# A selective scan laid out as 16 states by 8 channels per tile, with VectorE finishing 8 of 48 steps itself

### What does this kernel compute?

```python
# 48 states n, 128 channels d, position l; u, delta, Bm, Cm come from projections
dA = jnp.einsum('bld,dn->bldn', delta, A)
dB_u = jnp.einsum('bld,bld,bln->bldn', delta, u, Bm)
shifted = jnp.pad(dA[:, 1:], ((0, 0), (1, 1), (0, 0), (0, 0)))[:, 1:]
dA_cumsum = jnp.exp(jnp.cumsum(shifted[:, ::-1], axis=1))[:, ::-1]
xs = jnp.cumsum(dB_u * dA_cumsum, axis=1) / (dA_cumsum + 1e-12)
y = jnp.einsum('bldn,bln->bld', xs, Cm) + u * D
```

### What does the change do?

A step no longer holds one state for 128 channels but 16 states (partition p holds state p // 8 of a third) for 8 channels (p % 8): 16 groups of channels times 3 thirds of the states are again 48 steps. B and C in this layout (`Bt`, `Ct`) are the same for all groups of channels and are loaded once for a block; `delta` and `dsum` are loaded for each group of channels. ScalarE's queue writes the four arrays to DRAM scratch, and SyncE reads them back with each row repeated over partitions. TensorE replicates `du` (`pulled`) once in three steps and sums over the 16 states as it adds up (`folded`). The products behind the scan are no longer `q = (m+1)*C`, `z = q*xs` but `w = xs*C` and `m*w`, both on GpSimd, and TensorE adds both to the sum. In the 8 steps of `BOTH`, VectorE does `(m+1)*xs` and the product with C itself, and TensorE adds one array. The bf16 splits are gone, the token embedding is moved from VectorE to TensorE (16 matmuls in place of 4 transposes in a block), part of the last position's work changes engines, and the tables of places are other ones.

```diff
+BOTH = (5, 11, 17, 23, 29, 35, 41, 47)
...
+            def tile_loads(b, p, g):
+
+                k = g % 2
+                sp.dma_start(delta_t[:, k, :], delta_d[p, g * DR:(g + 1) * DR, :].unsqueeze(0)
+                             .to_broadcast([GR, DR, T])).then_inc(s[f"delta_in{k}"], 16)
+                sp.dma_start(dsum_t[:, k, :], dsum_d[p, g * DR:(g + 1) * DR, :].unsqueeze(0)
+                             .to_broadcast([GR, DR, T])).then_inc(s[f"dsum_in{k}"], 16)
+
+            def bc_load(p, k):
+
+                g, first = k // 2, k % 2 * DST
+                to = (Bt, Ct)[k % 2]
+                sp.dma_start(to[:, p, g, :], bc_d[p, first + g * GR:first + (g + 1) * GR, :].unsqueeze(1)
+                             .to_broadcast([GR, DR, T])).then_inc(s["bc_in"], 16)
...
# GpSimd
-                    N, p = i * DST + n, n % NX
-                    pool.wait_ge(s["x_done"], N + 1 + NBUF)
-                    pool.wait_ge(s["q_done"], N + 1 + NBUF)
-                    pool.wait_ge(s["y_added"], N + 1)
-                    pool.tensor_tensor(z[:, p, :], q[:, p, :], xs[:, p, :], ALU.mult).then_inc(s["z_done"], 1)
...
+                    if on_pool(n):
+                        pool.wait_ge(s["x_done"], N + 1)
+                        at_least(pool, "w_added", N - n + same_slot(n) + 1)
+                        at_least(pool, "z_done", pool_count(i, same_slot(n)))
+                        pool.tensor_tensor(img(wz[:, p, :], GRID), img(xs[:, p, :], GRID), head(Ct[:, ip, n % NG, :]),
+                                           ALU.mult).then_inc(s["w_done"], 1)
...
+                    if on_pool(n):
+                        pool.wait_ge(s["m_ready"], N + 1)
+                        pool.wait_ge(s["w_done"], pool_count(i, n))
+                        pool.tensor_tensor(m[:, n % 3, :], m[:, n % 3, :], wz[:, p, :], ALU.mult)\
+                            .then_inc(s["z_done"], 1)
...
# VectorE
-                    dve.wait_ge(s["B_ready"], N + 1)
-                    dve.wait_ge(s["z_done"], N + 1)
-                    dve.wait_ge(s["x_kept"], N + 1)
-                    dve.tensor_tensor(xs[:, px, :].rearrange("p (e l) -> p e l", l=GRID),
-                                      psB.rearrange("p b (e l) -> p (b e) l", l=GRID), head(du[:, ip, :]), ALU.mult)\
+                    if n % NG == 0:
+                        dve.wait_ge(s["du_set"], i * ND + n // NG + 1)
+                    if on_pool(n - 1):
+                        at_least(dve, "x_done", N)
+                    else:
+                        at_least(dve, "once_done", both_count(i, n - 1))
+                    dve.tensor_tensor(img(flat(psX), GRID), img(flat(psDU), GRID), head(Bt[:, ip, n % NG, :]), ALU.mult)\
                         .then_inc(s["dBu_done"], 1)
-                    side_work_at(3 * n, 0, work, i, ip, pre, post)
-                    dve.wait_ge(s["m_ready"], N + 1)
-                    dve.wait_ge(s["C_ready"], N + 1)
-                    dve.scalar_tensor_tensor(q[:, px, :], m[:, p, :], 1.0, psC.rearrange("p b c -> p (b c)"),
-                                             ALU.add, ALU.mult).then_inc(s["q_done"], 1)
-                    side_work_at(3 * n + 1, 0, work, i, ip, pre, post)
+                    side_work_at(3 * n, work, i, ip, pre, post)
+                    if on_pool(n):
+                        at_least(dve, "w_done", pool_count(i, same_slot(n)))
+                        at_least(dve, "x_kept", pool_count(i, same_slot(n)))
                     dve.wait_ge(s["a_ready"], N + 1)
                     dve.wait_ge(s["dBu_done"], N + 1)
-                    dve.tensor_tensor_scan(xs[:, px, :], a[:, p, :, :].rearrange("p e l -> p (e l)"), xs[:, px, :], 0.0,
-                                           ALU.mult, ALU.add).then_inc(s["x_done"], 1)
-                    side_work_at(3 * n + 2, 0, work, i, ip, pre, post)
+                    to = xs[:, p, :] if on_pool(n) else flat(psX)
+                    dve.tensor_tensor_scan(to, a[:, p, :, :].rearrange("p e l -> p (e l)"), flat(psX), 0.0, ALU.mult,
+                                           ALU.add).then_inc(s["x_done"], 1)
+                    side_work_at(3 * n + 1, work, i, ip, pre, post)
+                    if not on_pool(n):
+                        dve.wait_ge(s["x_done"], N + 1)
+                        dve.tensor_scalar(x_end[:, ip, n, :], flat(psX)[:, GRID - 1::GRID], 2.0, None, ALU.mult)\
+                            .then_inc(s["end_done"], 1)
+                        dve.wait_ge(s["m_ready"], N + 1)
+                        dve.wait_ge(s["end_done"], both_count(i, n))
+                        dve.scalar_tensor_tensor(flat(psX), m[:, n % 3, :], 1.0, flat(psX), ALU.add, ALU.mult)\
+                            .then_inc(s["v_done"], 1)
+                        dve.wait_ge(s["v_done"], both_count(i, n))
+                        dve.tensor_tensor(img(m[:, n % 3, :], GRID), img(flat(psX), GRID), head(Ct[:, ip, n % NG, :]),
+                                          ALU.mult).then_inc(s["once_done"], 1)
+                    side_work_at(3 * n + 2, work, i, ip, pre, post)
...
# TensorE
+            def pulled(o, g, src):
+
+                rows = slice(g // 4 * 32, g // 4 * 32 + 32)
+                return mm(o, w("pull")[rows, g % 4 * 128:(g % 4 + 1) * 128], src[rows])
+
+            def folded(g):
+
+                return w("fold")[:, 120 - g * DR:248 - g * DR]
...
+            def add_up(n, rhs):
                 for c in range(2):
...
+                    last = mm(psY[:, c, :], folded(n % DST // NG), rhs[:, c * BANK:(c + 1) * BANK], start=False, stop=False)
+                return last
+
+            def add_w(i, n):
+                if on_pool(n):
+                    pe.wait_ge(s["w_done"], pool_count(i, n))
+                else:
+                    pe.wait_ge(s["once_done"], both_count(i, n))
+                add_up(n, wz[:, n % 2, :] if on_pool(n) else m[:, n % 3, :]).then_inc(s["w_added"], 1)
+
+            def add_z(i, n):
+                if on_pool(n):
+                    pe.wait_ge(s["z_done"], pool_count(i, n))
+                    add_up(n, m[:, n % 3, :]).then_inc(s["z_added"], 1)
...
+                for n in range(DST):
+                    N = i * DST + n
+                    if n % NG == 0:
+                        at_least(pe, "dBu_done", N)
                         for c in range(2):
-                            add_up(N0 - n, (DST - n) % NX, c)
...
+                            last = pulled(psDU[:, c, :], n // NG, head(du[:, ip, :])[:, c * HI:(c + 1) * HI, :])
+                        last.then_inc(s["du_set"], 1)
+                    side_work_at(3 * n, work, i, ip, pre, post)
+                    if n >= 3 or post:
+                        add_z(i, n - 3)
+                    side_work_at(3 * n + 1, work, i, ip, pre, post)
...
+                    if n >= 2 or post:
+                        add_w(i, n - 2)
+                    side_work_at(3 * n + 2, work, i, ip, pre, post)
```

More of the change, by code:

```diff
@@ L48 @@
 NG, GR = 3, 16
+ND, DR = DIN // 8, 8
 BANK = 512
@@ L150, in build @@
         u_last = sb("u_last", [128, 2, BI])
+        delta_last = sb("delta_last", [128, 2, 4, BI])
+        du_twice = sb("du_twice", [128, 2, 4, BI])
+        Bt = sb("Bt", [128, 2, NG, T])
+        Ct = sb("Ct", [128, 2, NG, T])
+        delta_t = sb("delta_t", [128, 2, T])
+        dsum_t = sb("dsum_t", [128, 2, T])
         a = sb("a", [128, 2, BI, GRID])
[L153 to L156, removed]
+        m = sb("m", [128, 3, TM])
+        xs = sb("xs", [128, 2, TM])
+        wz = sb("wz", [128, 2, TM])
         x_end = sb("x_end", [128, 2, DST, BI])
@@ L165, in build @@
         hx = sb("hx", [128, TH])
[L166 to L170, removed]
-        ln_y = ln_sq
-        bias, bias_rest = ln_c[0:96, 0:BANK], ln_sq[0:64, 0:BANK]
-        comb3 = sb("comb3", [L, BI, 3, NE], BF16)
-        combT3 = sb("combT3", [3 * NE, T], BF16)
+        ln = sb("ln", [128, 3 * TH])
+        ln_c, ln_sq, ln_r = (ln[:, k * TH:(k + 1) * TH] for k in range(3))
+        ln_y = ln_sq
+        outT = ln[0:L, 0:2 * BANK].rearrange("p (e h c) -> p e h c", e=HI, h=2)
+        bias, bias_rest = ln[0:96, 0:BANK], ln[0:64, TH:TH + BANK]
+        bc_d = nc.dram_tensor("bc_scratch", (2, 2 * DST, T), F32, kind="Internal").ap()
+        delta_d = nc.dram_tensor("delta_scratch", (2, DIN, T), F32, kind="Internal").ap()
+        dsum_d = nc.dram_tensor("dsum_scratch", (2, DIN, T), F32, kind="Internal").ap()
         used = {"pre": 0, "post": 0}
@@ L231, in last_of, with flat, seen, seen_both @@
             return t2d.rearrange("p (e l) -> p e l", l=L)[:, :, GRID]
-        def over_n(t2d):
-            return t2d.unsqueeze(1).to_broadcast([128, DST, BI])
-        names = """packed_in x_in consts_set prepped mask_sel_ready tok_mean tokw_ready A_exp tok_step h_turned h_ready
+        def flat(two_banks):
+            return two_banks.rearrange("p b c -> p (b c)")
+        def seen(n):
```

(132 more changed lines are left out.)

382 lines of the change are left out of this document (150 added, 232 removed).

### Where does the old version spend its time?

One profiled execution on the slowest core, in us unless ns is written; L12 is line 12 of the kernel. 1 busy time (PEld: TensorE's weight loads), 2 busy tenths in 40 slices (PEclk: granted clock), 3 DMA queues, 4 the chain that ended last, 5 costly groups with the idle time before them and its releaser, 6 DMA issues.

```text
span 2616.4 us, 22383 instructions
## 1 busy us (share of the span) xinstructions
PE 1910.8 (73%) x7084; PEld 847.4 (32%) x7084; DVE 2256.6 (86%) x1652; ACT 1492.2 (57%) x1950; POOL 1345.5 (51%) x614
## 2 busy tenths in 40 slices
PE   4576777687776787777876876868777678778764
PEld 2232223242332423333332422324233242224242
DVE  2599999999899988999999898898889998999812
ACT  3584547566475655655565654856547565457513
POOL 0558554943467434763549435484346843554310
PEclk9598888897898887888888878879779888889865
DMA  1000000000000000000000000000000000000000
GB/s 68 17 0 1 0 1 17 0 1 1 21 1 0 1 6 17 0 1 1 5 16 1 1 0 6 17 1 1 1 5 1 0 1 5 1 0 1 5 1 4
DMA packets 17397, 14.44 MB, mean 6 GB/s; under 512 B 8816, under 2 KB 17008, under 8 KB 17136
## 3 DMA queue, kind: packets, MB, share of 16 engines
q1 hardware_dynamic: 17264, 12.84, 1.6%
HBM read 10.71 MB, written 2.13 MB: 5 GB/s over the span
## 4 chain that ended last, share of the span: by engine, by line
DVE 36%; issue 29%; PE 19%; ACT 10%; POOL 5%; DVEq 1%; DMA 0%; POOLq 0%; SPq 0%; ACTq 0%
PE ps L925 19%; DVE xs L914 16%; DVE xs L903 8%; DVE q L909 3%; ACT a L632 2%; POOL z L428 2%; POOL room L379 2%; DVE room L703 1%; DVE room L778 1%; ACT m L636 1%; ACT L459 1%; ACT ln_r L461 1%; ACT room L539 1%; DVE room L861 1%; DVE room L871 1%
## 5 line engine op out<-in xcount | busy, mean ns | idle before, releaser
L428 POOL TENSOR_TENSOR z<-q,xs 128x1024 f32<-128x1024 f32 x384 | 944.8, 2461 | 966.5 <-DVE xs L914 799.4
L914 DVE TENSOR_TENSOR_SCAN xs<-a,xs 128x1024 f32<-128x1024 f32 x384 | 1047.3, 2727 | 0.2
L925 PE MATMUL ps<-z,half_ident 128*128 128x512 f32 x1536 | 897.6, 703 | 13.2 <-POOL z L428 13.2
L925 PE MATMUL ps<-stack,sel 96*128 96x512 bf16 (+1 forms) x2304 | 526.6, 354 | 299.3 <-DVE xs L903 207.9
L903 DVE TENSOR_TENSOR xs<-ps,du 128x1024 f32<-128x1024 f32 x384 | 462.5, 1204 | 86.8 <-PE ps L925 81.0
L636 ACT ACTIVATE m<-dsum,eps_col,Ahalf 128x1024 f32<-128x1024 f32 x384 | 472.2, 1230 | 0.6
L909 DVE SCALAR_TENSOR_TENSOR q<-m,ps 128x1024 f32<-128x1024 f32 x384 | 463.4, 1207 | 0.3
L632 ACT ACTIVATE a<-delta,Aneg 128x1008 f32<-128x1008 f32 x384 | 430.6, 1121 | 0.1
L925 PEld LDWEIGHTS ps<-z,half_ident 128*128 128x128 f32 x1536 | 326.2, 222 | 282.4 <-issue 221.1
L615 ACT ACTIVATE x_end<-xs 128x16 f32<-128x16 f32 x384 | 86.1, 224 | 562.9 <-DVE xs L914 562.3
L925 PEld LDWEIGHTS ps<-stack,sel 96*128 96x128 bf16 x2304 | 150.3, 103 | 717.2 <-DVE xs L903 349.0
(11 more groups left out here) (152 smaller groups left out, 1528.8 us busy)
## 6 DMA issues: line engine op xcount, KB each, us to landing
xin<-x_dram SPq DMA_DIRECT2D x16, 512.0 KB, 4.5
out_dram<-outT SPq DMA_DIRECT2D x16, 130.0 KB
pack<-packed_dram SPq DMA_DIRECT2D x1, 1276.5 KB, 6.0
room<-packed_dram SPq DMA_DIRECT2D x1, 992.0 KB, 7.9
```

Source lines behind the costliest of these rows:

```text
L428: pool.tensor_tensor(z[:, p, :], q[:, p, :], xs[:, p, :], ALU.mult).then_inc(s["z_done"], 1)
L914: dve.tensor_tensor_scan(xs[:, px, :], a[:, p, :, :].rearrange("p e l -> p (e l)"), xs[:, px, :], 0.0, ALU.mult, ALU.add).then_inc(s["x_do ...
L925: return pe.matmul(o, lhsT, rhs, start=start, stop=stop, skip_group_check=True)
```

### How fast was the old version?

| what | value |
|---|---|
| time, median of 3 runs | 2616.25 us (2609.59 to 2626.66) |
| span of the profiled execution, which has no time of its own besides | 2616.4 us |
| VectorE busy | 2256.6 us, 86%, 1652 instructions |
| TensorE busy | 1910.8 us, 73%, 7084 instructions |
| ScalarE busy | 1492.2 us, 57% |
| GpSimd busy | 1345.5 us, 51% |
| of it, the two kinds of bf16 splits of B and C | 99.4 and 96.7 us |
| granted TensorE clock, mean | 0.831 of full speed |
| HBM read and written | 12.8 MB, 5 GB/s |

### Did it help?

Run time went up by 4.4%.

The changed kernel took 2741.1 us (2732.42 to 2747.38, 4 runs) against 2621.45 us for the kernel before in the same runs: a ratio of 1.0444, 95% interval 1.0386 to 1.0503. It is slower, by about 120 us; 2,240 us had been forecast.

What follows compares the result with a forecast made beforehand. VectorE was taken to bound the kernel, GpSimd nearly equal: 2,616 us, minus 480 and about 20 for the embedding, plus 50 for waits and 75 for stalls, gives about 2,240 us; range 2,120 to 2,420 us in 8 of 10 cases.

Steps and rivals of the forecast that it cites:

- What VectorE would gain: VectorE's product with B, q and scan: q leaves 320 steps, scan about 2,280 ns; about 1,490 us, 480 less.
- VectorE and GpSimd exclude each other where both read SBUF: Operations on either engine reading two SBUF operands seem to exclude each other; a tiny VectorE one took 2.37 us.
- a second bound next to VectorE: GpSimd: 640 products of about 2,360 ns plus other work, about 1,715 us, next to VectorE's roughly 1,750.
- The way in which the forecast had seen a slower kernel: GpSimd's products stretch to 3.6 us each: GpSimd needs about 2,510 us, kernel about 2,700; slower by over 1%: chance 0.08.
- Transfers: Transfers should hide behind the steps; no time added.
- the step that failed: TensorE's 1,664 large sums and replications at 703 ns: 1,170 us, against 1,400 before; no term in the total.
- The sum at the last position: TensorE's sum over the states at the last position of each image; the prediction names no time for it.
- The waits: Waits between dependent operations, 50 us, and stalls between VectorE and GpSimd with two buffers, 60 to 80, summed as 75.

Runs made afterwards that it cites:

- one more sum: Against the changed kernel, TensorE adds a zero-weight sum of one bank of w in each of 320 steps; 2868.4 us, ratio 1.093 to the kernel before.
- the sums of w short: Against the changed kernel, TensorE's sums of w take 64 columns of each bank instead of 512 in 320 steps; 2659.3 us.
- all sums short: Against the changed kernel, TensorE's sums of w and m times w take 64 columns of each bank instead of 512 in all 384 steps; 2632.28 us.

### Why was the forecast wrong?

**The main cause of the slower result** is TensorE: the change puts more work on it than it takes off. Its busy time rose by 470 us, to 2,381.1 (87% of the span), and its share of the chain that ended last from 19% to 68%. Two pieces of that work are each worth more than the loss of 120 us. With the large sums over the states made from the upper bf16 halves of the products, the kernel took 2544.5 us, 197 less than the 2741.1 of the changed kernel and 0.969 of the kernel before (0.964 to 0.975). With 46 of the 48 states left out of the sum at the last position of each image, it took 2575.6 us, 165 less and 0.980 of the kernel before (0.975 to 0.986).

The second piece stops every engine: for 13.9 of its 20.64 us in the block looked at, nothing but TensorE worked, and VectorE waited 143.6 us in all for it, once in each of the 8 blocks. In the new layout the states lie on the partitions, so this sum moved from one VectorE reduction of 1.45 us in each block to 96 short TensorE instructions in a row of 20.64 us. Without it the change would have been a gain of 2%; with it, it is a loss of 4.4%. That run leaves most of the sum out, and no cheaper way to make it was tried, so what a remedy would win is not shown.

**What VectorE would gain: right.** The forecast had VectorE's three main operations of a step fall by 480 us to about 1,490; together with the two more that VectorE does in 8 of 48 steps, these operations now take 472.1 + 731.5 + 146.7 + 78.6 + 78.3 = 1,507 us, and its busy time fell by 478. The scan, expected at 2,280 ns with one operand in PSUM, took 2,286. That VectorE and GpSimd exclude each other where both read SBUF still shows in the changed kernel's timeline, on a small operation of VectorE that starts behind a product and ends just after it:

```profile
1234.28 2.35 POOL L500 TENSOR_TENSOR m<-m,wz 128x1024 f32<-128x1024 f32 x1
1234.38 2.39 DVE L903 TENSOR_TENSOR room<-room,pack 65x128 f32<-65x128 f32 x1
```

The Trainium skill, "SBUF — State Buffer", section "SBUF: two separate sides", says that such a VectorE operation with two SBUF inputs and a GpSimd operation that reads SBUF lock each other out for a whole instruction; the 2.39 us beside 2.35 us agree, and so do scans that have one operand in PSUM and are no longer held up (2,286 ns in place of 2,727).

**GpSimd: near in size, but no bound.** 1,715 us were forecast, as a second bound next to VectorE; 1,620.5 were measured. With its second product cut to 64 of 1,024 columns, GpSimd lost 650 us and the kernel 36. The way in which the forecast had seen a slower kernel, products stretched to 3.6 us, did not happen: they took 2.23 and 2.37 us.

**Transfers: right.** They were to hide behind the steps; with 117 of 188 MB left out the time changed by 2.5 us.

**TensorE: the step that failed.** The forecast said that TensorE's large sums and the replications of `du` over the partitions would need 1,170 us, as 1,664 products at 703 ns, against 1,400 for the sums and the replications of B and C before; so TensorE had no term in its sum. They are fewer products than before (1,664 in place of 2,304), but 1,536 of those were bf16, one instruction each, and all of these are float32. The 703 ns was one instruction, and a float32 product of 512 columns is two. The row of before showed it: 1,536 instructions for 384 steps are four a step, where the code makes two products. And the 1,400 was busy time (897.6 for the sums and 502.1 for the replications, the row below), the 1,170 a count times a mean. The two don't go together, since the instructions overlap: 1,536 x 703 ns are 1,080 us, and their busy time is 897.6.

```profile
L925 PE MATMUL ps<-stack,sel 96*128 96x512 bf16 x1536 | 502.1, 434 | 282.4 <-DVE xs L903 207.9 <-DVE q L909 61.6 <-POOL stack L384 4.4
```

By one measure throughout, the 768 products of before are 897.6 us, 1.17 us each, and 1,664 of them 1,945 us, above VectorE's forecast 1,750: TensorE would have been seen to become the busiest engine. Measured are 1,740 us (816.8 + 642.6 + 280.8), 340 more than before in place of 230 less. The Trainium skill, "FP8 and Floating Point Precision", section "TensorE Precision Notes", says that true float32 takes four passes through the array; reading the upper halves as bf16 brought the sums from 1,459 to 603 us although the clock fell to 0.650, which fits in direction.

This explains a part of the miss: the 197 us of the run with bf16 halves. With most of the last position's sum left out as well the kernel took 2401.6 us, so on top of that the large sums are worth 174 us. Both figures are net of the lower granted clock.

**The sum at the last position: left out.** The forecast put it at nothing, though the changed kernel has a loop over 48 states for it on TensorE, in order with the sums that free the buffers. It is the 165 us above.

**The waits: too small.** The forecast allowed 50 us for waits between dependent operations and 75 for the stalls between VectorE and GpSimd. The miss of 501 us is 165 for the short sum, 174 for the large ones, and 162 that stay when both are shortened. There VectorE is busy 1,775.5 of 2,397.0 us, idle 622, where 360 (idle before) + 125, or 485, were allowed. Its two largest waits in that trace are 132.8 us ahead of the scans (96.2 of it for ScalarE's `a`) and 124.2 ahead of the products with B (73.8 of it for TensorE). No run takes these 162 us apart. Part of them can be the clock, which stood at 0.658 there and 0.871 in the changed kernel: with the large sums shorter, TensorE was granted less, and the untouched replication of `du` took 410.6 us in place of 280.8. What TensorE's lower time would be worth at an unchanged clock stays open.

### What carries over to other kernels?

Before a layout moves a sum from the free axis to the partitions, price every sum over that axis, the small ones too: here a row of short matmuls was paid in full, since the work that frees the buffers of the main loop stood behind it on the same engine. Count the instructions of a row against the calls in the code, and forecast in the measure in which the row is read, busy time with busy time, for every engine and not only for the busiest one. When an experiment takes work off TensorE, look at the granted clock first: the untouched matmuls tell how much of the saving was given back.

### What did the runs show of the hardware that was not expected?

- The mean granted clock was lower in each run that shortened TensorE's large sums and higher in the one that added some: 0.906 with one more sum, 0.871 as changed, 0.789 with the sums of w short, 0.650 with sums of bf16 halves, 0.568 with all sums short. The same 512 instructions that replicate `du` took 256.9, 280.8, 346.8, 417.5 and 443.0 us. Not every saving lowers the clock: with most of the sum at the last position left out it rose to 0.892.
- The 96 short sums at the last position ran at the 1.2 GHz level although TensorE was busy without a gap; the window on them (stretch, length; busy us and instructions of PE, PEld, DVE, ACT, POOL; then the granted clock, the DMA share and GB/s):

```profile
1348.20:1368.80 20.60, 20.60 (x98) 20.60 (x98) 3.21 (x2) 0.00 (x0) 6.52 (x3) 0.50 0.03 6
```

  The clock was down before they began: it was 1.00 up to 1,341.7 us, then TensorE stood still for 3.25 us, and it was 0.50 from 1,346.5 us on. The 20.6 us without a gap did not bring it back.
- Each of these instructions took 0.215 us (20.64 / 96) for 16 columns. The four instructions of 512 columns right behind them, still at 0.50, took 3.76 us, 0.94 each: a 32nd of the columns cost nearly a quarter of the time. The weight loads are busy for the whole stretch too.
